# First layer: the blocks of all images in one line, norms and softmax in pieces between taps, projection 18 blocks behind, statistics inside the last blocks

### Which function is being tuned?

```python
# x: 8 images, 192 channels, 128 x 128, float32
def _gn(v, G=32, eps=1e-5):                 # mean and variance per image over 6 channels x all pixels
    ...
    return ((g - m) / jnp.sqrt(s + eps)).reshape(v.shape)

def _L0_conv_ref(x, w_qkv, w_dw, w_proj, temperature):
    qkv = jnp.einsum('oc,bchw->bohw', w_qkv, x)            # 192 -> 576 channels
    qkv = conv_general_dilated(qkv, w_dw, ...)             # depthwise 3x3
    q, k, v = jnp.split(qkv, 3, axis=1)                    # each (b, 4 heads, 48, h*w)
    q = _f_normalize(_custom_normalize(q)); k = _f_normalize(_custom_normalize(k))   # over all pixels
    attn = softmax(jnp.einsum('bhcn,bhdn->bhcd', q, k) * temperature, axis=-1)       # 48 x 48 per head
    out = jnp.einsum('bhcd,bhdn->bhcn', attn, v)
    return jnp.einsum('oc,bchw->bohw', w_proj, out)

x = x + _L0_conv_ref(_gn(x), ...)       # layer 0: the change acts here
x = x + _L1_conv_ref(_gn(x), ...)       # layer 1: elementwise likelihood, untouched
```

### What does the change do?

One line of blocks.

The blocks of all images form one line: the transposes and the Gram sums of an image's last block are done in the first block of the next image, its norms and softmax in pieces between the taps of the second block, and the projection runs 18 blocks behind instead of 16. The statistics of the projected image b-2 are closed in the second last block of image b, those of the input of image b+1 in its last block, and each in four pieces (`aggregate`, `square_means`, `spread`, `scale`) between taps. The bias and the first row of the next image are computed at the end of the last block. The small results on TensorE move from the bank of the fourth tile to spare columns of the banks of the transposes, and the first row to banks 2 and 3. Two blocks of the projection of the last but one image run after the last block of the last image, among the pieces of its softmax. `att_gram`, `att_norms`, `att_rows`, `att_logits` and `att_shares` are the body of the old `attention`, cut at its waits. The loads and stores on SyncE and the order on ScalarE follow, and so do the wait values. No arithmetic is added or left out.

```diff
         def images(eng, image):
 
-            image(0, False, True)
-            with hinted(eng, 1, NB - 1) as b:
-                image(b, True, True)
-            image(NB - 1, True, False)
+            image(0, False, False, True)
+            image(1, False, True, True)
+            with hinted(eng, 2, NB - 1) as b:
+                image(b, True, True, True)
+            image(NB - 1, True, True, False)
+
+        def middle(eng, b, slots_of):
+            j0 = 1
+            if isinstance(b, int) and b == 1:
+                slots_of(1)
+                j0 = 2
+            with hinted(eng, j0, HB - 1) as j:
+                slots_of(j)
+
+        LAG = NBLK + 2
...
+            def x_means(b):
+                group_means(gx, mv[:, :, 0], TR, GX, "mv_ready", "mg_ready", b)
+
+            def x_spread(b):
+                group_means(gx, gs[:, 2, :], TR, GX + 2, "q_ready", "vg_ready", b)
+
+            def y_means(b, bank=TR):
+                group_means(gy, mvy[:, :, 0], bank, GY, "mv_ready", "mg_ready", b)
+
+            def y_spread(b, bank=TR):
+                group_means(gy, gsy[:, 2, :], bank, GY + 2, "q_ready", "vg_ready", b)
+
...
+            def first_row(b):
                 pe.wait_ge(row_loaded, b * 32 + 32)
                 ge(pe, evac_done, b * 81)
-                ge(pe, d3_evac, b * NBLK)
+                ge(pe, ya_done, b * NBLK - LAG)
                 for t in range(5):
-                    o = ps[:, 0, t * W:t * W + W] if t < NT else ps[:, 1, 0:W]
+                    o = ps[:, 2, t * W:t * W + W] if t < NT else ps[:, 3, 0:W]
                     mm(o, ws_a[:, t * 128:t * 128 + 128], xra[:, :], stop=False)
...
-                step(0, 1)
-                proj_and_3(0, 1)
-                tg(0, 0, True)
-                with hinted(pe, 1, HB) as j:
-                    step(j, 0)
-                    proj_and_3(j, 0)
-                    tg(j - 1, 1, False)
-                    step(j, 1)
-                    proj_and_3(j, 1)
-                    tg(j, 0, False)
-                pe.wait_ge(t4_evac, b1 * NBLK)
-                if has_y:
-                    group_norm(gy, b - 1)
+                def proj(j, s):
+                    y = y0 if isinstance(j, int) and j == 0 else y1
+                    if not y:
+                        return
+                    by, jy = (b - 2, HB - 1) if isinstance(j, int) and j == 0 else (b - 1, j - 1)
+                    pe.wait_ge(evac_done, b * 81 + j * 10 + (5 * s + 5))
+                    proj_sums(by, jy, s, *y_banks(s, False), b * NBLK + j * 2 + (s + 1))
+
+                conv1x1(0, 0)
+                conv_tile4(0, 0)
+                proj(0, 0)
+                taps_of_3(0, 0)
+                if past:
+                    tg(b - 1, HB - 1, 1)
+
+                conv1x1(0, 1)
+                conv_tile4(0, 1)
+                if past:
+                    norm_select(b - 1)
+                proj(0, 1)
+                if past:
+                    attn_transpose(b - 1)
+                taps_of_3(0, 1)
+                if past:
+                    pe.wait_ge(A["gram"], b)
+                    pe.wait_ge(A["nq"], b)
+                mm(ps[0:96, GR, 0:192], zt[:, 0:96], zt[:, 0:192])
+                tg(b, 0, 0)
+                if past:
+                    pe.wait_ge(tr_evac, b * 128 + 8)
+                    attn_proj(b - 1)
+
+                def slots_of(j):
+                    conv1x1(j, 0)
+                    conv_tile4(j, 0)
+                    proj(j, 0)
+                    taps_of_3(j, 0)
+                    tg(b, j - 1, 1)
+                    conv1x1(j, 1)
+                    conv_tile4(j, 1)
+                    proj(j, 1)
+                    taps_of_3(j, 1)
+                    tg(b, j, 0)
+
+                middle(pe, b, slots_of)
+                J = HB - 1
+                conv1x1(J, 0)
+                if y0:
+                    y_means(b - 2)
+                conv_tile4(J, 0)
+                if y0:
+                    y_spread(b - 2)
+                proj(J, 0)
+                taps_of_3(J, 0)
+                if y0:
+                    pe.wait_ge(gy["ve_ready"], b - 1)
+                tg(b, J - 1, 1)
+
+                conv1x1(J, 1)
                 if has_next:
-                    group_norm(gx, b + 1)
-                tg(HB - 1, 1, False, True)
+                    x_means(b + 1)
+                conv_tile4(J, 1)
+                if has_next:
+                    x_spread(b + 1)
+                proj(J, 1)
+                taps_of_3(J, 1)
+                if has_next:
+                    bias_sums(b + 1)
+                    pe.wait_ge(bias_ready, b + 2)
+                tg(b, J, 0)
+                if has_next:
+                    first_row(b + 1)
 
             images(pe, image)
-            norm_select(NB - 1)
-            attn_transpose(NB - 1)
-            attn_proj(NB - 1)
-            proj(NB - 1, 0, 0)
-            proj(NB - 1, 0, 1)
+            N = NB - 1
+            tg(N, HB - 1, 1)
+            pe.wait_ge(evac_done, NB * 81)
+            pe.wait_ge(d3_evac, NB * NBLK)
+            pe.wait_ge(yb_done, N * NBLK - 2)
+            proj_sums(N - 1, HB - 1, 0, 0, 2)
+            norm_select(N)
+            pe.wait_ge(yb_done, N * NBLK - 1)
+            proj_sums(N - 1, HB - 1, 1, 0, 2)
+            attn_transpose(N)
+            y_means(N - 1, T4O)
+            pe.wait_ge(A["nq"], N + 1)
+            attn_proj(N)
+            y_spread(N - 1, T4O)
+            pe.wait_ge(yb_done, N * NBLK)
+            pe.wait_ge(gy["ve_ready"], N)
+            for s in range(2):
+                proj_sums(N, 0, s, *y_banks(s, True))
             with hinted(pe, 1, HB) as j:
                 for s in range(2):
-                    proj(NB - 1, j, s)
-            group_norm(gy, NB - 1)
+                    pe.wait_ge(yb_done, j * 2 + (N * NBLK + s - 1))
+                    proj_sums(N, j, s, *y_banks(s, True))
+            y_means(N, T4O)
+            y_spread(N, T4O)
...
+            def square_means(g, m_, s_, col, b, bank=TR):
                 dve.wait_ge(g["mg_ready"], b + 1)
-                nc.vector.tensor_tensor(gs[:, 0, :], mv[:, :, 0], ps[:, T4O, 0:2], ALU.subtract)
-                nc.vector.tensor_scalar(gs[:, 5, :], ps[:, T4O, 0:2], -1.0, None, ALU.mult).then_inc(g["dev_ready"], 1)
+                nc.vector.tensor_tensor(s_[:, 0, :], m_[:, :, 0], ps[:, bank, col:col + 2], ALU.subtract)
+                nc.vector.tensor_scalar(s_[:, 5, :], ps[:, bank, col:col + 2], -1.0, None, ALU.mult).then_inc(g["dev_ready"], 1)
                 dve.wait_ge(g["dev_ready"], b + 1)
-                nc.vector.tensor_tensor(gs[:, 1, :], gs[:, 0, :], gs[:, 0, :], ALU.mult).then_inc(g["dsq_ready"], 1)
+                nc.vector.tensor_tensor(s_[:, 1, :], s_[:, 0, :], s_[:, 0, :], ALU.mult).then_inc(g["dsq_ready"], 1)
                 dve.wait_ge(g["dsq_ready"], b + 1)
-                nc.vector.tensor_tensor(gs[:, 2, :], gs[:, 1, :], mv[:, :, 1], ALU.add).then_inc(g["q_ready"], 1)
+                nc.vector.tensor_tensor(s_[:, 2, :], s_[:, 1, :], m_[:, :, 1], ALU.add).then_inc(g["q_ready"], 1)
+
+            def spread(g, s_, col, b, bank=TR):
                 dve.wait_ge(g["vg_ready"], b + 1)
-                nc.vector.tensor_scalar(gs[:, 3, :], ps[:, T4O, 2:4], GN_EPS, None, ALU.add).then_inc(g["ve_ready"], 1)
-                dve.wait_ge(g["sd_ready"], b + 1)
...
+                def plain(j, s):
+                    conv_taps(b, j, s, 0, 5)
+                    if y1:
+                        proj(b - 1, j - 1, s, False)
+                    conv_taps(b, j, s, 5, 8)
+                    if has_next:
                         x_stats(b + 1, j, s)
 
-                turn(0, 0)
-                turn(0, 1)
-                with hinted(dve, 1, HB - 1) as j:
-                    turn(j, 0)
-                    turn(j, 1)
-                turn(HB - 1, 0)
-                turn(HB - 1, 1, True)
-                attention(b, has_y)
+                def slots_of(j):
+                    plain(j, 0)
+                    plain(j, 1)
+
+                conv_taps(b, 0, 0, 0, 5)
+                if y0:
+                    proj(b - 2, HB - 1, 0, False)
+                conv_taps(b, 0, 0, 5, 8)
+                if has_next:
+                    x_stats(b + 1, 0, 0)
+
+                if past:
+                    att_gram(b - 1)
+                conv_taps(b, 0, 1, 0, 1)
+                if past:
+                    att_norms(b - 1)
+                conv_taps(b, 0, 1, 1, 3)
+                if past:
+                    att_rows(b - 1)
+                conv_taps(b, 0, 1, 3, 4)
+                if past:
+                    att_logits(b - 1)
+                conv_taps(b, 0, 1, 4, 5)
+                if y0:
+                    proj(b - 2, HB - 1, 1, False)
+                    y_aggregate(b - 2)
+                if past:
+                    att_shares(b - 1)
+                conv_taps(b, 0, 1, 5, 6)
+                if past:
```

(173 more changed lines are left out.)

341 lines of the change are left out of this document (156 added, 185 removed).

### What does the profiler show before the change?

One profiled execution on the slowest core, in us unless ns is written; L12 is line 12 of the kernel. 1 busy time (PEld: TensorE's weight loads), 2 busy tenths in 40 slices (PEclk: granted clock), 3 DMA queues, 4 the chain that ended last, 5 costly groups with the idle time before them and its releaser, 6 DMA issues. The chain is left out here.

```text
span 10006.3 us, 206430 instructions
## 1 busy us (share of the span) xinstructions
PE 9253.4 (92%) x69680; PEld 4277.0 (43%) x69680; DVE 8862.8 (89%) x8697; ACT 6594.3 (66%) x7136; POOL 1659.5 (17%) x1276
## 2 busy tenths in 40 slices
PE   6999989899899898998996599999999999999998
PEld 3444444444444444444442244444444444444443
DVE  6988978788789788887884799999999999999999
ACT  3545445444454454454541599999999999999998
POOL 0000000000000000000000133333333333333332
PEclk9999989999899899999998799999999999999999
DMA  3236545455465464564547344444444444444444
GB/s 106 72 85 171 161 127 166 126 167 161 127 168 159 129 174 126 160 168 117 154 134 263 81 119 119 120 120 119 120 119 121 118 120 119 121 120 119 121 119 105
DMA packets 719855, 1331.50 MB, mean 133 GB/s; under 512 B 106800, under 2 KB 457152, under 8 KB 719120
## 3 DMA queue, kind: packets, MB, share of 16 engines
q1 hardware_dynamic: 717392, 1322.55, 49.2%
q10 hardware_dynamic: 1792, 0.01, 0.0%
q0 software_dynamic: 64, 0.07, 0.0%
HBM read 817.67 MB, written 504.57 MB: 132 GB/s over the span
## 5 line engine op out<-in xcount | busy, mean ns | idle before, releaser
L1251 DVE SCALAR_TENSOR_TENSOR acc<-pbuf,dwc,acc 128x1024 f32<-128x1024 f32 x3072 | 3716.3, 1278 | 534.1 <-ACT acc L673 522.0
L824 PE MATMUL ps<-t0b,w 64*64 64x456 f32 x10656 | 2230.1, 546 | 267.4 <-ACT t0b L756 251.3
L824 PE MATMUL ps<-zb,w 64*64 64x456 f32 x10656 | 2216.3, 542 | 0.0
L824 PE MATMUL ps<-zb,w3h 64*64 64x456 f32 x10656 | 2215.5, 547 | 0.0
L824 PE MATMUL ps<-t2b,w3t 64*64 64x456 f32 x10656 | 2185.9, 542 | 0.0
L1436 DVE SCALAR_TENSOR_TENSOR zb<-t1b,cur,zb 128x1368 f32<-128x1368 f32 x888 | 1638.4, 1845 | 0.0
L1430 DVE SCALAR_TENSOR_TENSOR zb<-xr,cur,ps 128x1368 f32<-128x1368 f32 x888 | 1449.5, 1632 | 71.8 <-PE ps L824 48.7
L824 PEld LDWEIGHTS ps<-t0b,w 64*64 64x64 f32 x10656 | 818.9, 133 | 1483.2 <-issue 1481.8
L772 ACT ACTIVATE t2b<-ps,cur 128x1368 f32<-128x1368 f32 x888 | 1244.1, 1401 | 269.0 <-PE ps L824 267.1
L756 ACT ACTIVATE t0b<-xr,cur 128x1368 f32<-128x1368 f32 x888 | 1346.0, 1516 | 72.4 <-POOL w3t L564 72.4
L824 PEld LDWEIGHTS ps<-zb,w 64*64 64x64 f32 x10656 | 909.3, 133 | 999.2 <-issue 992.8
(11 more groups left out here) (171 smaller groups left out, 10285.0 us busy)
## 6 DMA issues: line engine op xcount, KB each, us to landing
xr<-x_scratch SPq DMA_DIRECT2D x740, 342.0 KB, 4.9
x_scratch<-yxa SPq DMA_DIRECT2D x112, 1536.0 KB, 5.8
x_scratch<-yxb SPq DMA_DIRECT2D x224, 384.0 KB, 7.4
sxa<-in_x_dram SPq DMA_DIRECT2D x128, 512.0 KB, 5.6
v_scratch<-acc SPq DMA_DIRECT2D x512, 128.0 KB, 2.5
yxa<-in_x_dram SPq DMA_DIRECT2D x128, 512.0 KB, 6.6
va<-v_scratch SPq DMA_DIRECT2D x128, 512.0 KB, 7.5
xd<-x_scratch SPq DMA_DIRECT2D x740, 85.5 KB
```

What stands on the lines that cost most here:

```text
L824: return nc.tensor.matmul(o, l, r, start=start, stop=stop, **kw)
L1251: nc.vector.scalar_tensor_tensor(out=a, in0=pbuf[:, s, t, dy:dy + RB, dx:dx + W], scalar=dwc[:, t, TAPS[n]:TAPS[n] + 1], in1=a, op0=ALU.mu ...
```

### How long did it take before?

| | before |
|---|---|
| time, median of 3 (us) | 10010.54 |
| time of the profiled execution (us) | 10008.11 |
| its span (us) | 10006.3 |
| busy, TensorE (PE) | 9253.4 us, 92% |
| busy, VectorE (DVE) | 8862.8 us, 89% |
| busy, ScalarE (ACT) | 6594.3 us, 66% |
| PE matmuls | 69680, of them 4 x 10656 in the second layer |
| mean granted TensorE clock | 0.972 |

### What did the forecast say?

TensorE was taken to bound the first layer inside an image, but not between images. From 10010.5 us, 238 came off for seven boundaries and 8 were added for the tail: 9780 us, range 9710 to 9870.

### What happened to the run time?

Change in run time: -1.2%.

The kernel took 9890.9 us (median of four executions, 9866.5 to 9909.4), against 10011.3 us before in the same comparison: a ratio of 0.988, 95% interval 0.986 to 0.989. That is 120 us faster, where 230 were forecast. The profiled execution is the longest of the four: 9909.4 us, span 9907.5. The four executions of the kernel after spread over 43 us, those of the kernel before over 9.5 us; what follows shows one thing that can differ from execution to execution.

What follows compares the result with a forecast made beforehand.

Steps and rivals of the forecast that it cites:

- The boundary: Between two images in the first layer: of a 48 us gap, 14 us stay as new waits and overfull blocks, leaving 34.
- Counting seven boundaries in full: First layer, all seven boundaries between images: each gives back 34 us, 238 us in all.
- The tail: After the last image: two stand-alone projection blocks and one more statistics chain add 5 to 10 us.
- The second layer stays as it is: Second layer, after the images: no change in its time.
- The strongest way to the other side: Blocks beside each boundary: TensorE waits for VectorE at every handshake, over 50 us per image, about 10050 us; slower 0.05.

### Why was the prediction right in direction and wrong in size?

- **The boundary: right, nearly to the microsecond.** The forecast was 34 us back for each boundary between images, out of a gap of 48, with 14 left for new waits and overfull blocks. The mean of the seven intervals went from 665.6 to 631.4 us, 34.2, that of the five inner ones from 669.2 to 635.2. TensorE, busy 39.70 us in 60 at a granted clock of 0.60 around a boundary, is now busy 76.4 in 80 at 0.94 or more.
- **Counting seven boundaries in full: a term mis-sized by 25 us.** The forecast took seven times 34 (238 us) off. The seven intervals did shrink by 239.6 us, but the first mark, the sums of the first image, came at 683.0 instead of 656.9 us, because it now stands behind a block of the next image, while the last image has no next one to hide its drain behind. Net 213.4 us.
- **The tail: right.** Two more projection blocks and one more chain of statistics were put at 5 to 10 us; 7.8 were measured.
- **"The second layer stays as it is": the step that failed.** The forecast put its change at nothing. Its instructions are the same, but in the profiled execution, the longest of the four, it took 4599.8 us instead of 4493.0, 106.8 more, and that is the main cause of the missing gain. In it an elementwise instruction of VectorE (zb<-t1b) and two of GpSimd (dif and lik), all in SBUF, hold each other up, and there are two rhythms. In the fast one zb<-t1b loses 0.4 us, TensorE and ScalarE set the pace, and an iteration takes 9.73 us. In the slow one it loses 0.8 us, TensorE waits for VectorE, and an iteration takes 10.06. A load for which VectorE waited 1.61 us turned the kernel from the fast to the slow rhythm, and 391 of 444 iterations ran there: 391 times 0.33 is 129 us, less the 18 by which its fast rhythm is quicker than that of the kernel before, against the 106.8 measured.
- **Shown by runs.** With SyncE, which issues those loads and is full, relieved of 2 of about 11 transfers per iteration, the kernel after took 9774.3 us in the median and 9783.0 at most, with no wait for the load: the whole loss was gone. That this is close to the forecast of 9780 is partly luck: 25 us too many were counted at the boundaries, and the second layer is 18 us shorter than before. With GpSimd's two instructions made for 8 of 456 columns it took 9810.9 us, and zb<-t1b took 1.63 us throughout; it had no slow rhythm, but VectorE waited 67 times for the load. A single delay of 1.2 us on VectorE in the kernel before brought the same slow rhythm with nothing else changed; it held for 13 iterations and ended at a wait of 1.11 us for TensorE. Delays of 1.8 and 2.4 us at the same place did not bring it.
- **Why the kernel before is spared: argued, not isolated.** Its SyncE is as full, 92% issuing, but VectorE waits for TensorE up to 0.9 us at the end of a pass of its loop, 30.7 us in 3800 us. Such waits give SyncE time, and would end a slow stretch early. The kernel after, in its fast rhythm, has none over 0.2 us inside the loop, and a pass takes 116.98 us instead of 117.5. That alone does not use SyncE up: in one execution of the kernel after with SyncE's code moved, 25 such passes went by with the load issued 6.6 to 7.1 us ahead of its need in the mean, until SyncE took 119.0 us for a pass.
- **What the place of SyncE's code does: nothing that could be shown.** With 810 waits that are already met ahead of it the kernel before took 10010.0 us, no change. With 214 of them in the kernel after, one program took from 9788.7 to 9893.7 us; in the profiled execution, the 9788.7, only 31 iterations were slow. That the others differ by when the slow rhythm sets in is likely, and not shown.
- **Open:** why the waits for TensorE at the end of a pass are shorter in the kernel after, though its loop is the same code (its place in TensorE's program has changed; that was not tried), and what makes some passes of SyncE 1 to 2 us longer.

The strongest way to the other side, in-order handshakes that stop TensorE at every piece, did not occur: it stood idle 2.05 us at most at a time in the boundary around 1960 us.

### What carries over to other kernels?

A change in one stage can move a later one whose code it doesn't touch, when that stage has several engines within a few per cent of full: check how the later stage runs in the trace, not only that its code is the same. Where two engines read and write SBUF at once, look at the offset between their instructions and not at the mean durations; a small shift can decide which of them waits. Before the cost of a collision is counted, look at which engine waits for which: the same kind of collision cost nothing while TensorE and ScalarE set the pace, and 0.33 us per iteration once TensorE waited for VectorE. And count the issuing engine of the DMAs as an engine: here SyncE had almost no time left, at 0.89 us from one issue to the next and 11 issues per iteration, while the profile's part on busy time doesn't list it and the DMA engines were half idle.

### What was not expected of the hardware?

- The same loop has two rhythms, each of which holds, 9.73 and 10.06 us, and one execution can hold both: fast for 31 iterations, slow for 391, fast again. A wait of 0.71 us for a late load did not turn it, one of 1.61 us did, and one of 0.83 us did with SyncE's code moved; of delays made by small instructions in the kernel before, 1.2 us did, 1.8 us (grown to 2.7 by a collision) and 2.4 us did not.
- The kernel before has the slow rhythm too, for its last 17 iterations, after one wait of 2.04 us at nl where the loop ends.
- GpSimd's lik takes 1.16 us when it comes first and 2.38 us when it comes behind zb<-t1b; waiting is booked as busy time of the one that waits, which made VectorE look busier (199 of 200 us) when the kernel was slower.
